# The order of ScalarE's and the field loads' work in the prologue of a cross-network kernel

## The diff under test

Three edits, all in the prologue. SyncE issues chunk 2's layer-0 loads, `load_layer0(1, 0)`, ahead of chunk 0's `load_x1(0, 0)`. ScalarE runs a one-column Copy before its first store. ScalarE's stores, copies and ReLUs between the weights' rounding and the body are put in another order: the store of chunk 3 stands between chunk 1's two copies, and the store of chunk 4 between chunk 2's two copies and ahead of chunk 1's ReLU.

```diff
             load_layer0(0, 0)
             load_layer0(0, 1)
+            load_layer0(1, 0)
             load_x1(0, 0)
-            load_layer0(1, 0)
             spread_hidden(0, 0)
             load_layer0(1, 1)
             sync_body(0)
...
             act.dma_start(raw1[:, :], w1_in).then_inc(w1_loaded, 16)
+
+            act.wait_ge(feat_clear, 1)
+            act.activation(direct1[:, 0, 0:1], feat[:, 0, 0:1], ACT.Copy)
             store_fields(act, 0, 0)
             store_fields(act, 0, 1)
...
             store_fields(act, 1, 0)
-            for k in body_steps(-1)[:2]:
-                copy_x(-1, k)
+            copy_x(-1, 5)
+            store_fields(act, 1, 1)
+            copy_x(-1, 6)
             act.wait_ge(bias_loaded, 32)
             finish_layer0(0, 0, last_unit(-2, STEPS + 6))
-            store_fields(act, 1, 1)
-            for k in body_steps(-1)[2:]:
-                copy_x(-1, k)
+            copy_x(-1, STEPS + 5)
+            store_fields(act, 2, 0)
+            copy_x(-1, STEPS + 6)
             finish_layer0(0, 1, last_unit(-1, 6))
-            store_fields(act, 2, 0)
             for k in body_steps(0)[:2]:
                 copy_x(0, k)
             scalar_body(0)
```

## What the kernel has to compute

```python
e = jnp.stack([tbl_0[ids[:, 0]], ..., tbl_39[ids[:, 39]]], axis=1)     # 512 x 40 x 32
h0 = relu(einsum('bid,bjd,ijs->bsd', e, e, W0) + b0)                   # layer 0, 128 outputs
next_hidden, direct0 = h0[:, :64, :], h0[:, 64:, :]
direct1 = relu(einsum('bid,bjd,ijs->bsd', e, next_hidden, W1) + b1)    # layer 1, 128 outputs
z = sum(concatenate([direct0, direct1], axis=1), axis=-1)
h = relu(concatenate([z, dense_ctx], axis=1) @ W_top1 + b_top1)
h = relu(h @ W_top2 + b_top2)
y = h @ W_top3
```

## Where the time went without the edit

| | before |
|---|---|
| median of 3 runs | 739.09 us (738.39 to 739.93) |
| the profiled execution's own time | 740.94 us |
| its span | 739.1 us |
| TensorE matmul busy | 688.7 us, 93% |
| VectorE busy | 611.9 us, 83% |
| GpSimd busy | 602.0 us, 81% |
| ScalarE busy | 415.8 us, 56% |
| bytes moved by DMA | 133.04 MB, mean 180 GB/s |

### One profiled run, no edit

One profiled execution on the slowest core, in us unless ns is written; L12 is line 12 of the kernel. 1 busy time (PEld: TensorE's weight loads), 2 busy tenths in 40 slices (PEclk: granted clock), 3 DMA queues, 4 the chain that ended last, 5 costly groups with the idle time before them and its releaser, 6 DMA issues.

```text
span 739.1 us, 8517 instructions
## 1 busy us (share of the span) xinstructions
PE 688.7 (93%) x2276; PEld 432.3 (58%) x2276; DVE 611.9 (83%) x421; ACT 415.8 (56%) x548; POOL 602.0 (81%) x378
## 2 busy tenths in 40 slices
PE   0448889999999999999999999999999999999998
PEld 0114556666666666666666666666666666666664
DVE  1239869999999999999999999999999999997860
ACT  0205636566666556656666656756666655665442
POOL 5526699899999999999999999999999997666550
PEclk9977989999999999999999999999999999999999
DMA  5898999999999999888889888888889988744200
GB/s 141 184 194 179 216 207 231 212 203 210 206 207 207 207 217 199 192 199 192 197 196 216 198 197 186 194 183 202 192 192 210 210 197 196 172 103 97 58 0 1
DMA packets 78462, 133.04 MB, mean 180 GB/s; under 512 B 42526, under 2 KB 45854, under 8 KB 70382
## 3 DMA queue, kind: packets, MB, share of 16 engines
q1 hardware_dynamic: 67632, 127.40, 77.3%
q0 software_dynamic: 5120, 2.63, 2.2%
q10 hardware_dynamic: 5694, 2.83, 1.5%
HBM read 95.07 MB, written 4.20 MB: 134 GB/s over the span
## 4 chain that ended last, share of the span: by engine, by line
PE 87%; POOL 5%; DMA 5%; issue 2%; ACT 0%; ACTq 0%; SPq 0%; POOLq 0%
PE acc L448 38%; PE acc L453 16%; PE acc L454 15%; PE acc L455 15%; POOL rows L416 3%; DMA fields<-rows 3%; POOL zl L404 2%; DMA rows<-table_dram,idx 2%; PE acc L736 1%; DMA idx_base<-idx_base_dram 1%; PE xr L731 0%; PE xr L728 0%; PE acc L743 0%; PE zv L731 0%; PE zv L728 0%
## 5 line engine op out<-in xcount | busy, mean ns | idle before, releaser
L404 POOL TENSOR_TENSOR zl<-z,zh 128x1024 fp32r<-128x1024 f32 x186 | 443.2, 2391 | 49.2 <-ACT zh L316 45.5
L448 PE MATMUL acc<-z,raw 128*128 128x512 f32 (+1 forms) x728 | 349.7, 602 | 42.0 <-DVE z L373 42.0
L373 DVE TENSOR_TENSOR z<-xr,h 128x2048 f32<-128x2048 f32 (+1 forms) x160 | 297.4, 1860 | 35.6 <-ACT xr L299 19.2
L316 ACT ACTIVATE zh<-z 128x1024 fp32r<-128x1024 f32 x186 | 196.8, 1058 | 141.8 <-DVE z L373 99.4
L448 PEld LDWEIGHTS acc<-z,raw 128*128 128x128 f32 (+1 forms) x728 | 140.2, 193 | 148.0 <-issue 116.8
L453 PE MATMUL acc<-zh,w1h 128*128 128x512 f32 x384 | 204.1, 532 | 5.6 <-POOL zl L404 5.6
L373 DVE TENSOR_TENSOR z<-xr,r 120x2048 f32<-120x2048 f32 x64 | 126.4, 2015 | 40.8 <-DMA r<-fields 35.9
L454 PE MATMUL acc<-zh,w1l 128*128 128x512 f32 x384 | 152.9, 398 | 0.0
L455 PE MATMUL acc<-zl,w1h 128*128 128x512 f32 x384 | 152.8, 398 | 0.0
L416 POOL DMA_INDIRECT rows<-table_dram,idx_slot x130 | 124.9, 961 | 24.2 <-issue 21.4
L453 PEld LDWEIGHTS acc<-zh,w1h 128*128 128x128 f32 x384 | 73.1, 190 | 50.8 <-issue 28.7
(11 more groups left out here) (38 smaller groups left out, 220.0 us busy)
## 6 DMA issues: line engine op xcount, KB each, us to landing
x<-fields SPq DMA_DIRECT2D x32, 1280.0 KB, 8.6
h<-hd SPq DMA_DIRECT2D x128, 256.0 KB, 6.1
r<-fields SPq DMA_DIRECT2D x32, 768.0 KB
s<-fields SPq DMA_DIRECT2D x64, 192.0 KB
r<-fields SPq DMA_DIRECT2D x32, 192.0 KB
s<-fields SPq DMA_DIRECT2D x64, 48.0 KB
fields<-rows SPq DMA_DIRECT2D x27, 80.0 KB
rows<-table_dram,idx_slot POOLq DMA_INDIRECT x130
```

The costliest lines, as they stand in the source:

```text
L316: act.activation(zh[0:p, at, :, :], source, ACT.Copy).then_inc(high_done, 1)
L373: dve.tensor_tensor(to, x, other, ALU.mult).then_inc(mul_done, 1)
L404: pool.tensor_tensor(zl[0:p, at, :, :], z[0:p, z_slot(k, first):z_slot(k, first) + 2, :], zh[0:p, at, :, :].bitcast(f32), ALU.subtract).th ...
L448: mm = pe.matmul(acc, raw[:, place * S0:(place + 1) * S0], z[0:p, z_slot(k, b), :], start=start, stop=stop)
```

## A guess before measuring

The prediction took the prologue as bound by TensorE waiting for products, and these for field loads on a nearly saturated DMA side. 739.1 less 8.5 (7, 1.5 and 0) gave 730.6 us, 8 in 10 between 724.5 and 736.5.

## Timing with the edit

New time over old: 0.9963, so close to no change.

| | before | after |
|---|---|---|
| median of 8 runs | 739.12 us (738.39 to 741.64) | 737.37 us (734.26 to 745.98) |
| ratio to before, 95% interval | | 0.9963 (0.9949 to 0.9976) |
| the same kernel again, 10 runs | 739.36 us (31 runs) | 736.74 us (735.42 to 737.81) |
| ratio, 95% interval | | 0.9966 (0.9951 to 0.9982) |

What follows compares the result with a forecast made beforehand.

Steps and rivals of the forecast that it cites:

- What TensorE wins in the prologue reaches the end one for one: TensorE has no gaps from about 130 us on, so idle time won in the prologue should shorten the end equally.
- The second and third chunks' matmuls are done by 58 us: Prologue, TensorE: with x behind the third chunk's loads, both chunks' matmuls should be done when x and h land, 56 to 58.
- Layer 1 starts near 58.5 instead of 65.5 us: 7 us: Prologue, TensorE: layer 1 no longer starts behind 14 of the 18 matmuls that begin at 57.81; 7 us won.
- Store and loads of the fourth chunk (chunk 3 in the code's count from 0) come some 10 us earlier: Prologue, ScalarE's store, issued at 44.25 behind a copy and a ReLU, and the loads it frees: some 10 us earlier.
- They fill the gap at 56 to 60 us: DMA engines, share 0.49 between 56 and 60: the fourth chunk's earlier store and loads should fill this gap.
- The 5.3 us stall near 90 us loses 1.5 us: TensorE lacks 5.3 us between 86 and 96; the second chunk's earlier h should take away 1.5 us.
- The table load is worth nothing: Prologue: the table load leaves a stretch where the first product waits for r anyway; worth 0.
- The other side, layer 1 late because of the fourth chunk's loads, 742 us: Prologue: x and h share DMA with the fourth chunk's loads, land near 70; layer 1 3 us later; slower 0.06.

## Afterwards

### Why the prediction was wrong

The forecast was 730.6 us, 8.5 us faster, with 736.5 as the upper bound; the changed kernel took 737.4 us in its first eight runs and 736.7 in ten more, by the ratios some 2.6 us less than before. The direction held and the size did not.

The main cause: between 28 and 130 us the DMA engines are busy 0.96 of the time before the change and 0.98 after it, and the change takes no byte away from them. It puts a lead of 0.8 MB into the stretch up to 90 us, worth 3.9 us at the 208 GB/s seen there. That the bytes bind was shown on the kernel before by taking bytes away and touching no wait in program order: with 1.15 MB less of chunk 0's x (its layer 1 is then not computed in full) it took 734.3 instead of 738.5 us, more than the whole change brings. On the changed kernel the same bytes less gave 733.3 us, with runs from 730 to 742, which points the same way and is no proof.

The sum had two terms, 7 us from layer 1's earlier start and 1.5 us from the stall near 90 us. The failed step is that the start's gain would stay and grow behind it. In the two traces compared, TensorE's idle time ahead of layer 1 fell by 6.8 us, but its stalls behind it, on the low parts that GpSimd makes, grew by 1.4 us instead of shrinking by 1.5. These traces are 5.5 us apart and the medians 2.6; where the other 2.9 us go in a usual run no trace shows.

Point by point:

- *What TensorE wins in the prologue reaches the end one for one.* It held from the last stall on, and not from layer 1's start. TensorE runs without a gap but for 0.8 us near the end from 95.12 us before and from 90.68 us after, and the rest of the span is 644.0 and 642.9 us. Of the 6.1 us that layer 1 started earlier, 4.4 were left there.
- *The second and third chunks' matmuls are done by 58 us.* Nearly: the third's began at 52.85 instead of 57.81 us and were done when layer 1 began, at 60.66. They could have begun at 50.3, as they did when chunk 4's store was put back behind the copy and the ReLU, but that gained no time: 736.9 us.
- *Layer 1 starts near 58.5 instead of 65.5 us: 7 us.* It started at 60.66 instead of 66.75, 6.1 us earlier. As a term of the sum it was too large: layer 1's first matmuls need only h, but the split ones behind them need GpSimd's low parts, and those stand behind five gathers that wait for chunk 3's store. The first split matmul moved from 68.17 to 64.81 us, 3.4 us. The forecast had left GpSimd out.
- *Store and loads of the fourth chunk (chunk 3 in the code's count from 0) come some 10 us earlier.* This step failed. The store was put down to its place behind a copy and a ReLU; freed from both, it still waited for the chunk's gathered rows and went out at 38.78 instead of 44.25, 5.5 us earlier. Its way to landing then grew from 15 to 17 us amid the loads, so it landed 3.3 us earlier, and the loads behind it followed at 57.37 instead of 60.72.
- *They fill the gap at 56 to 60 us.* In part: the DMA share there went from 0.49 to 0.66. In return it fell from 1.07 to 0.84 between 32 and 38 us, where x had been in flight and SyncE now waits for a store. The forecast saw the gap that closes and not the one that opens.
- *The 5.3 us stall near 90 us loses 1.5 us.* It lost 1.1 (5.26 to 4.19), while the stalls on low parts ahead of it grew from 0.32 to 2.79 us.
- *The table load is worth nothing.* Not measured by itself. It moved from 23.79 to 2.26 us, and the first matmul starts 0.4 us earlier, 28.68 instead of 29.08.
- *The other side, layer 1 late because of the fourth chunk's loads, 742 us.* It did not come about in the run of 735.42 us, where layer 1 came earlier. Something like it did in two of the changed kernel's 18 runs, near 746 us: in the trace of one, the fourth chunk's loads ran ahead of chunk 4's store, GpSimd waited for that store until 77.3 us, and the first split matmul began at 79.97 instead of 68.17. What came late was the low part, not x and h.

ScalarE's edits by themselves bring nothing: 739.3 us, ratio 1.0 (0.9982 to 1.0017). With x ahead, chunk 3's gathered rows land too late for the earlier place of their store to matter (43.80 instead of 38.78). SyncE's reordering by itself took 739.05 us, but its ten runs are of two kinds, six at 735 to 740 and four at 744 to 748 us, and the one trace is of the second kind; whether it carries the gain in the first kind stays open.

Taking GpSimd's waits away is no cure. A rows buffer of its own for chunk 5 removed all 7.0 us of TensorE's stalls on low parts up to 100 us, and the kernel took 735.8 us, no less than the changed kernel within the noise (ratio 0.9963 to before, as there): the same microseconds came back as waits for gathers and stores elsewhere. That is what a stretch bound by transfers looks like from the engines' side.

### What to carry to other kernels

Where the DMA engines are nearly always busy, as here with 0.94 of the 62 us from 28 to 90 us, an order of loads and stores mostly moves the gaps that are left. Price such a change by the idle DMA share of the windows and not by the longest wait on an engine: 0.06 of 62 us is 3.7 us, an estimate, against 8.5 forecast and 2.6 measured. For a store or a gather, take the time to landing from the same stretch, 15 to 17 us here and not 2, and follow who waits for that landing in program order, on every engine that does. Before moving a store ahead, see whether its data is there by then. To tell a bound of bytes from one of order, take bytes away and leave the order.

### What the runs showed that was not expected

A store that lands earlier can make the kernel slower. In a run of the changed kernel with chunk 7's gathers moved to a later step, chunk 3's store had landed by 48.8 us, some 7 us before that of the 735.42 us run of the changed kernel; SyncE then sent chunk 3's loads and chunk 1's x ahead of chunk 4's store, which went out at 53.67 us and landed at 76.7, after 23 us, and held GpSimd 22.0 and TensorE 13.8 us. The run took 744.95 us. The traced runs of 745.98 us (the changed kernel itself) and 746.97 us (SyncE's reordering alone) show the same: those loads from 48.2 and 48.6 us, chunk 4's store at 53.9 and 55.0, landed at 77.3 and 78.7, and TensorE waiting 13.5 and 14.1 us. In every traced run under 741 us the store went out ahead of those loads.

Runs of 744 to 748 us are 16 of the 68 of kernels with SyncE's reordering and all the bytes; neither the kernel before (741.6 us at most) nor ScalarE's edits alone (740.5) had one. Whether chunk 4's store goes out before or after those loads thus goes with about 8 us, and it is decided by landings within a few us; no run here changes that order alone. The Trainium skill, page "DMA: Bandwidth & Descriptors", section "Queues, rings and completion order", says that each DMA engine takes turns between the queues it has work for, a packet at a time; no run here isolates that, and it is left open whether the small packets of the store are what makes it wait for the large ones of x.
